# An attention layer with a gated branch on eight cores: 64-row pairs for the value projections, later first value sums, another order at both ends

## The chip, the cores and the metric

The kernel runs on all 8 cores of one Trainium2 chip. Each core takes 2048 of the 16384 query rows and computes keys and values of its whole batch element for itself; the cores exchange nothing. The metric is the device time of the slowest core in microseconds.

## The reference

The input x has the shape (2, 8192, 1024). The second normalisation (inside `_L0_attn_ref`) acts on rows that are already normalised.

```python
xn = layernorm(x)
# attention branch, 16 heads of 64, h = layernorm(xn) * ln_scale + ln_bias
c_q, c_kv = h @ w_down_q.T, h @ w_down_kv.T                 # 512 columns each
q, k, v = heads(c_q @ w_up_q.T), heads(c_kv @ w_up_k.T), heads(c_kv @ w_up_v.T)
q, k = rope(q), rope(k)                                     # all 64 columns of a head
s = softmax(q @ k.T / 8) @ v
s = merge(s) @ w_out.T + xn
# gated branch
logits = xn @ router_w.T + router_b
f = xn @ base_w.T + base_b + 2 * lora(xn, softmax(logits))  # 8 experts of rank 8
return x + s * silu(f)
```

## The kernel before

The work of a core is one list of steps, made by `_plan()` before the program is built; every engine then walks the list and issues its own part of each step, in that order. So the list fixes the order on each engine and in each queue, and semaphores do the rest. SP issues most loads and stores, GpSimd the others; each of them also waits in order.

Attention runs over 8 blocks of 1024 keys (b), 8 groups of two heads (g) and 4 chunks of 512 queries (c). One (b, g, c) is a visit, 256 in all; it has 8 tiles of 128 keys, so there are 2048 tiles (i). In blocks 0 and 7 the chunks are the outer loop, else the groups. For each tile the list has `EX` (ScalarE: the exponential of 128x1024 scores, line 872, bf16 to `probs`) and `QK` for the tile after next (TensorE: two 64-row matmuls, one for each head of the group, line 818, into banks 0 to 3). After every odd tile comes `AV` (TensorE: 2 x 16 matmuls, line 842, value sums with a column of ones for the softmax's denominator, into banks 4 and 5). After tile 7 comes `SP` (DVE: the two banks are added to `accU`, line 1005; in block 0 copied, line 1002). The next visit's first AV waits for that.

After every even tile TensorE takes some matmuls of the `units`, the list of `_units()`, each with a due tile (None: before the first scores). A planner (`credit`, `need`) spreads them by due tile. A unit fills one of two banks, 6 or 7, and DVE empties it (step `E`). The units:

- `T` 8 transposes of a normalised x tile (x in `x_ring`, normalised by ScalarE or GpSimd to `h_ring`, lines 901 and 1351); `C`, `CQ` the down projections of a 512-row chunk (8 matmuls of 512 columns each); their first use waits for weights that DVE scales by ln_scale (`BM`, line 950)
- `K`, `Q` the up projections, two halves of 4 matmuls; DVE evicts with the rope's four multiplications (lines 1108 to 1114), then adds (1120, 1122), and SP stores to k_h, q_h (`RS`, line 1257)
- `V` the value projections, 4 matmuls of 128 rows for 128 keys and 8 heads (line 801); DVE copies to `vst`, two buffers for a pair of units each (line 1131), and SP stores to v_h (`VS`, line 1265)
- `RL`, `GT`, `FB` the gated branch, with ScalarE's tanh (`TH`, line 926) and small exponentials (`GE`)
- `AT`, `O` transposes of the divided sums (`NO`, DVE) and the output projection, 8 matmuls; DVE multiplies by the gate and adds what `XA` made ready (line 1181, 1184)

`KL`, `VL`, `QL` are SP's loads of a visit's keys, values and queries (lines 1280, 1293, 1304); in before, KL and VL of a group are issued together once both are stored. `ST` are the statistics of two x tiles, four bn_stats in one go (line 960); `RT` a chain of DVE and ScalarE steps after the last T. `XG` loads x and the stored gate for an output half tile, and `XA` normalises x on GpSimd (line 1395) and then takes two DVE steps (lines 1054, 1056). The last chunk's AT and O come after the last exponential. `hold` and `with_unit` place single steps by hand.

Of the kernel before, what the change touches and what calls it, by code (L numbers as in the profile page):

```python
# [9 lines left out]
ALU = mybir.AluOpType  # L10
# [117 lines left out]

def _units():


    todo = []

# [14 lines left out]

    for t in range(4):
        add(("T", t), None)  # L150
    for j in range(4):
        add(("C", 0, j), None)
    for j in range(4):
        add(("CQ", 0, j), None)
        if j % 2:
            add(("T", 3 + j), None)
            add(("T", 4 + j), None)
    rope("K", 0, 0, None)
    rope("Q", 0, 0, None)
    for t in range(4):  # L160
        add(("V", t, 0), None)
    for m in range(4):
        add(("C", 1, m), None)
    rope("K", 1, 0, None)
    for t in range(4, 8):
        add(("V", t, 0), None)
    kk(0, 1, 16 - 12)
    rope("Q", 0, 1, 16 - 12)
    vv(0, 1, 32 - 12)
    rope("Q", 0, 2, 32 - 12)  # L170
    kk(0, 2, 32 - 12)
    rope("Q", 0, 3, 48 - 12)
    kk(0, 3, 48 - 12)
    for m in range(4):
        add(("CQ", 1, m), 64 - 16)
    for gq in range(4):
        rope("Q", 1, gq, 64 + 16 * gq - 12)
        add(("T", 8 + gq), 64 + 16 * gq - 12)
    for m in range(4):
        add(("CQ", 2, m), 128 - 16)  # L180
    for gq in range(4):
        rope("Q", 2, gq, 128 + 16 * gq - 12)
        add(("T", 12 + gq), 128 + 16 * gq - 12)
        add(("C", 2, gq), 128 + 16 * gq - 12)
    for m in range(4):
        add(("CQ", 3, m), 192 - 16)
    for gq in range(4):
        rope("Q", 3, gq, 192 + 16 * gq - 12)
        add(("T", 16 + gq), 192 + 16 * gq - 12)
        add(("C", 3, gq), 192 + 16 * gq - 12)  # L190
    for b in range(1, NB):
        t0 = 256 * b - 24
# [16 lines left out]
    for j in range(4):  # L209
        add(("GT", j), 1856)  # L210
    for t in range(16):
        add(("FB", t, 0), 1856)
        if t < 12:
            add(("RL", t + 4), 1856)
        add(("FB", t, 1), 1856)
        if 3 <= t < 15:
            add(("GT", t + 1), 1856)
# [3 lines left out]
def _plan():  # L221
# [4 lines left out]
    names = [u for u, _ in todo]  # L226
    done_in_plan = set()
    later = {}
    nrope = {}
    for u in names:  # L230
        if u[0] in ("Q", "K") and u[3] == 0:
# [4 lines left out]
            ("ST", 4): 22, ("LN", 4): 25, ("H", 8): 28, ("H", 9): 32,  # L236
            ("X", 12): 34, ("ST", 5): 36, ("X", 13): 38, ("LN", 5): 39}


    with_unit = {("C", 0, 1): [("ST", 2)], ("C", 0, 2): [("LN", 2)],  # L240
                 ("C", 0, 3): [("NM", 2), ("H", 4)],
# [1199 lines left out]
```

## Time and profile before

| | us |
|---|---|
| median of 3 runs | 2192.91 (2191.35 to 2196.38) |
| the profiled execution | 2200.55 |
| its span on the slowest core (core 6) | 2198.9 |
| spans of the 8 cores | 2181.5 to 2198.9 |
| granted TensorE clock of the cores | 0.976 to 0.981 of 2.4 GHz |
| ScalarE busy, share of the span | 1954.5, 89% |
| TensorE matmuls busy (pipelined) | 1945.1, 88% |
| DVE busy | 912.1, 41% |

The trace is of the slowest core. An engine's busy share tells little by itself here, since both ScalarE and TensorE are near 90%; what matters is, in each stretch of the span, whether ScalarE runs exponentials without a break, and if not, which wait stands at the end of the break.

### The profile page before, as it was taken

To read this page: it belongs to the slowest core of one execution; us is meant where nothing else is said; L and a number is where in the kernel's file an instruction comes from. 1 tells how busy PE (TensorE), PEld (TensorE's weight loads), DVE (VectorE), ACT (ScalarE), POOL (GpSimd) and SP (SyncE) were. 2 spreads that over 40 slices of the span, in tenths; PEclk is the share of its full clock that TensorE was granted. 3 is DMA by queue.
4 is the path that set the end of the run, shared out by engine and by line. 5 is a ranking of instruction groups with operands and counts; after the bars stand their busy time and mean duration, and the time that the engine had idled before them with its cause. 6 is when DMAs were issued, how large, how long until landed. Compare 5 with 4: busy or idle time off the path is not lost.

```text
span 2198.9 us, 60462 instructions; the slowest of 8 cores (2181.5 to 2198.9 us)
## 1 busy us (share of the span) xinstructions
PE 1945.1 (88%) x23299; PEld 975.6 (44%) x23664; DVE 912.1 (41%) x1627; ACT 1954.5 (89%) x2201; POOL 316.9 (14%) x144
## 2 busy tenths in 40 slices
PE   3668998999999999999999999999998888986996
PEld 2224444444444444444444444444444444443443
DVE  4556444433444343334434333433432222234566
ACT  3147897999999999999999999999999999996993
POOL 0013122014003101400320130010000000014232
PEclk9889999999999999999999999999999999998998
DMA  7544447332223223222322322233221221245663
GB/s 212 129 132 148 135 148 172 110 94 88 70 77 102 81 71 88 84 79 79 105 69 68 92 86 70 72 76 110 72 70 57 81 81 59 86 125 175 191 200 112
DMA packets 159268, 228.56 MB, mean 104 GB/s; under 512 B 14096, under 2 KB 104208, under 8 KB 157584
## 3 DMA queue, kind: packets, MB, share of 16 engines
q1 hardware_dynamic: 153552, 204.96, 32.2%
q0 software_dynamic: 5440, 19.70, 3.6%
q8 instruction: 200, 3.28, 0.6%
q14 instruction: 76, 0.62, 0.1%
HBM read 171.95 MB, written 59.24 MB: 105 GB/s over the span
## 4 chain that ended last, share of the span: by engine, by line
PE 60%; ACT 17%; DVE 9%; issue 8%; DMA 4%; SPq 1%; POOL 1%; DVEq 0%; another core or an unknown queue 0%; POOLq 0%; ACTq 0%
PE ps L818 22%; PE ps L842 19%; PE ps L801 18%; ACT probs L872 15%; DVE bst L960 2%; DMA ckv<-g_h 1%; DMA k_r<-k_h 1%; DVE accU L1005 1%; DVE rope L1112 1%; DVE rope L1114 1%; PE ps L754 1%; ACT wdkv L926 1%; DVE rope L1122 1%; POOL wkv L1395 1%; SPq L1197 1%
## 5 line engine op out<-in xcount | busy, mean ns | idle before, releaser
L872 ACT ACTIVATE probs<-ps 128x1024 bf16<-128x1024 f32 x2048 | 1913.0, 1125 | 164.9 <-PE ps L818 160.8
L818 PE MATMUL ps<-q_r,k_r 64*128 64x512 bf16 x4096 | 807.1, 388 | 59.7 <-ACT probs L872 33.8
L842 PE MATMUL ps<-v_r,probs 128*128 128x65 bf16 x16384 | 681.8, 194 | 61.2 <-DVE accU L1005 52.1
L842 PEld LDWEIGHTS ps<-v_r,probs 128*128 128x128 bf16 x16384 | 560.3, 98 | 298.1 <-issue 298.1
L818 PEld LDWEIGHTS ps<-q_r,k_r 64*128 64x128 bf16 x4096 | 215.2, 93 | 528.9 <-issue 474.0
L1351 POOL TENSOR_SCALAR h_r<-x_r,st,rr 128x1024 bf16<-128x1024 f32 x56 | 214.8, 3836 | 1168.8 <-PE ps L754 1073.9
L1005 DVE TENSOR_TENSOR accU<-ps,accU 128x520 f32<-128x520 f32 x224 | 156.4, 698 | 328.1 <-PE ps L842 327.4
L1131 DVE CAST vst<-ps 128x512 bf16<-128x512 f32 x128 | 88.1, 691 | 249.3 <-PE ps L801 193.0
L801 PE MATMUL ps<-wkv,ckv 128*128 128x512 bf16 x439 | 136.9, 387 | 22.0 <-issue 12.0
L801 PE MATMUL ps<-ckv,wkv 128*128 128x512 bf16 x432 | 136.5, 390 | 16.5 <-issue 10.9
L801 PE MATMUL ps<-xhT,wdkv 128*128 128x512 bf16 x411 | 129.8, 396 | 13.1 <-issue 8.3
L1108 DVE TENSOR_TENSOR rope<-ps,trig 128x512 bf16<-128x512 f32 x80 | 55.3, 691 | 132.1 <-PE ps L801 107.8
L1112 DVE TENSOR_TENSOR rope<-ps,trig 128x512 bf16<-128x512 f32 x80 | 55.1, 689 | 104.2 <-PE ps L801 91.4
L1097 DVE TENSOR_SCALAR ckv<-ps,vecs 128x512 bf16<-128x512 f32 x64 | 47.9, 749 | 121.4 <-PE ps L801 83.1
L1395 POOL TENSOR_SCALAR wkv<-wdu,st,own 128x512 f32<-128x512 f32 x32 | 73.6, 2303 | 133.5 <-DMA ckv<-g_h 129.0
L1382 POOL DMA_DIRECT2D g_h<-wdkv x32 | 17.3, 540 | 473.3 <-DVE wdkv L1061 473.3
L960 DVE BATCH_NORM_STATS2 bst<-x_r 128x6 f32<-128x512 f32 x128 | 78.9, 678 | 0.0
L801 PE MATMUL ps<-wdu,xhT 128*128 128x512 bf16 x208 | 67.4, 383 | 11.5 <-issue 5.9
L801 PE MATMUL ps<-x_r,xhT 128*128 128x512 bf16 x223 | 65.9, 401 | 11.8 <-DVE xhT L1174 6.3
L754 PE MATMUL ps<-ident,h_r 128*128 128x128 bf16 x512 | 48.8, 226 | 28.1 <-ACT h_r L901 21.8
L1081 DVE COPY xhT<-ps 128x1024 bf16<-128x1024 bf16 x64 | 44.0, 688 | 53.0 <-PE ps L754 52.7
L801 PEld LDWEIGHTS ps<-wkv,ckv 128*128 128x128 bf16 x512 | 32.8, 98 | 72.5 <-issue 66.5
(82 smaller groups left out, 794.8 us busy)
## 6 DMA issues: line engine op xcount, KB each, us to landing
x_r<-xb SPq DMA_DIRECT2D x64, 512.0 KB, 4.3
q_r<-q_h SPq DMA_DIRECT2D x256, 128.0 KB, 3.7
v_r<-v_h SPq DMA_DIRECT2D x112, 264.0 KB, 4.6
k_r<-k_h SPq DMA_DIRECT2D x112, 256.0 KB, 4.5
v_h<-vst SPq DMA_DIRECT2D x64, 264.0 KB, 3.1
k_h<-rope SPq DMA_DIRECT2D x128, 128.0 KB
g_h<-wdkv POOLq DMA_DIRECT2D x32, 256.0 KB, 2.3
wdu<-xb SPq DMA_DIRECT2D x32, 256.0 KB, 4.0
```

Of the source, the lines that this page charges most:

```text
L754: return e.transpose(bank_bf(b)[:, 128 * n:128 * (n + 1)], h_ring(unit[1])[:, 128 * n:128 * (n + 1)], ident[:, :])
L801: return e.matmul(bank(b), lhs, rhs, start=first, stop=last)
L818: mm = e.matmul(bank(2 * (i % 2) + h), k_r[64 * h:64 * (h + 1), ko:ko + 128], q_r[64 * h:64 * (h + 1), qo:qo + 512], start=True, stop=True)
L842: mm = e.matmul(bank(4 + h)[:, 65 * q:65 * (q + 1)], probs[:, po + 128 * q:po + 128 * (q + 1)], v_r[:, vo:vo + 65], start=(k == 0 and q == ...
L872: ins = e.activation(probs[:, p:p + 1024], ps[:, s:s + 1024], AF.Exp, scale=0.125)
L960: ins = e.bn_stats(bst[:, 12 * j + 6 * q:12 * j + 6 * q + 6], x_ring(t)[:, 512 * q:512 * (q + 1)])
L1005: e.tensor_tensor(dst, src, dst, ALU.add).then_inc(sem["spl"], 1)
L1108: e.tensor_tensor(rope[:, 0:512], bank(b), cos, ALU.mult)
L1112: e.tensor_tensor(rope[:, 1024:1536], bank(b), sin, ALU.mult)
L1131: e.tensor_copy(bass.AP(vst, 16 * VP * (n % 2) + 2 * VP * (t % 2), [[32 * VP, 128], [4 * VP, 4], [VP, 2], [1, 64]]), bank(b).rearrange("p ...
L1351: e.tensor_scalar(h_ring(t), x_ring(t), st[:, 2 * t:2 * t + 1], rr[:, t:t + 1], ALU.subtract, ALU.mult).then_inc(sem["hD"], 1)
L1395: e.tensor_scalar(ep_buf(2, n), ep_buf(0, n), st[:, 2 * t:2 * t + 1], own[:, 32 + t:33 + t], ALU.subtract, ALU.mult).then_inc(sem["xnD"], 1)
```

## The change

- Every V unit with a due tile over 64 (all of blocks 1 to 7) takes banks 6 and 7 together: of each of its four 128-row matmuls the first 64 rows go to bank 6 and the last 64 to bank 7, as two 64-row matmuls; DVE's eviction is a `reduce_sum` over the two banks. The planner ends a step at the border of such a unit.
- The AV steps of a visit come after tiles 2, 3, 5 and 7 instead of 1, 3, 5 and 7; units come after the other four.
- `ST` is split into one step for each x tile, `RT` into four steps; these, `GM` and `XA` are put at tiles 0 to 4 of a visit (`slot`). XG and XA of the first output tiles: XG eight tiles earlier, XA every five tiles.
- The beginning has a new order, with more in front of the first scores (K of the second head groups and two more V units); Q and K halves are woven with V, C, CQ and T units; KL and VL are issued each for itself; the loads of w_uq and w_uv come after two more x tiles.
- Due tiles: blocks 1 to 7 start 6 tiles later, the gated branch is due at 1842 instead of 1856, chunk 2's output 6 tiles earlier.
- The last chunk's output is split: heads 0 to 7 (`lo`) are divided, transposed and projected (4 matmuls for each half tile) in the last 32 tiles and added to what XA made; heads 8 to 15 (`NH`, `AH`, `CH`, `OH`, `EH`) come after the last exponential, with ScalarE copying the transposes, and eight banks for the eight output half tiles.

```diff
+def paired(todo):
+    return {unit for unit, due in todo
+            if unit[0] == "V" and due is not None and due > 64}
...
+    for unit in ([("C", 0, j) for j in range(4)] +
+                 [("CQ", 0, 0), ("CQ", 0, 1), ("T", 4), ("T", 5),
+                  ("CQ", 0, 2), ("CQ", 0, 3)] +
+                 [("K", 0, 0, 0), ("T", 6), ("K", 0, 0, 1), ("T", 7),
+                  ("C", 1, 0), ("Q", 0, 0, 0), ("C", 1, 1), ("Q", 0, 0, 1),
+                  ("C", 1, 2), ("C", 1, 3),
+                  ("K", 1, 0, 0), ("V", 0, 0), ("K", 1, 0, 1)] +
+                 [("V", t, 0) for t in range(1, 8)] +
+                 [("K", 0, 1, 0), ("V", 0, 1), ("K", 0, 1, 1), ("K", 1, 1, 0),
+                  ("V", 1, 1), ("K", 1, 1, 1)]):
+        add(unit, None)
+    for unit in weave(halves("Q", 0, 1), [("V", 2, 1), ("V", 3, 1)]):
+        add(unit, 5)
+    for unit in weave(halves("K", 0, 2) + halves("K", 1, 2) +
+                      halves("Q", 0, 2),
+                      [("V", t, 1) for t in range(4, 8)]):
+        add(unit, 32 - 12)
+    for unit in halves("Q", 0, 3) + weave(
+            [("CQ", 1, m) for m in range(4)],
+            halves("K", 0, 3) + halves("K", 1, 3)):
+        add(unit, 48 - 12 if unit[0] != "CQ" else 48)
...
-        t0 = 256 * b - 24
+        t0 = 256 * b - 18
...
+    with_unit = {("T", 3): [("BM", 0), ("ST", 2, 0), ("ST", 2, 1), ("LN", 2),
+                            ("NM", 2), ("WC", "dq"), ("WC", "uk"), ("H", 4)],
+                 ("C", 0, 2): [("BM", 1)],
+                 ("C", 0, 3): [("ST", 3, 0), ("ST", 3, 1), ("LN", 3),
+                               ("WC", "uq"), ("WC", "uv")]}
...
+    def slot(n):
+        while n % 8 in (5, 6, 7):
+            n += 1
+        return n
...
-        if i % 2:
-            add(("AV", i // 2))
+        if k in (2, 3, 5, 7):
+            add(("AV", i // 2 if i % 2 else i // 2 - 1))
...
-                                later.setdefault(i + 10 + n, []).append(("XG", n))
-                                later.setdefault(i + 17 + n, []).append(("XA", n))
+                            later.setdefault(i + 2 + n, []).append(("XG", n))
+                            later.setdefault(slot(i + 9 + 5 * n), []).append(
+                                ("XA", n))
...
+                if (pos > at and pos < len(todo) and
+                        (unit in pairs or todo[pos][0] in pairs)):
+                    break
...
+    for j in range(2):
+        add(("NH", j))
+    for j in range(2):
+        add(("AH", j))
+        add(("CH", j))
+    for n in range(24, 32):
+        add(("OH", n))
+        add(("EH", n))
+        add(("OS", n))
...
+            if unit in pairs:
+                e.matmul(bank(6), lhs[0:64], rhs[0:64],
+                         start=first, stop=last)
+                return e.matmul(bank(7), lhs[64:128], rhs[64:128],
+                                start=first, stop=last)
...
+            elif kind == "EH":
+                n = step[1]
+                y = ep_buf(1, n)
+                if n == 24:
+                    e.wait_ge(sem["loD"], 8)
+                e.wait_ge(sem["ohM"], n - 23)
+                chain(e.scalar_tensor_tensor(y, bank(HI_BANK[n - 24]), 0.5, y,
+                                             ALU.mult, ALU.mult))
+                e.tensor_tensor(y, y, ep_buf(2, n), ALU.add
+                                ).then_inc(sem["comb"], 1)
...
+                            e.reduce_sum(
+                                dst, bass.AP(ps_t, 3072,
+                                             [[4096, 128], [128, 4], [64, 2],
+                                              [1, 64], [512, 2]]), axis=AX.X
+                                ).then_inc(sem["unitE"], 1)
...
                 e.wait_ge(sem["unitE"], unit_done(("T", 4 * cc + 3)))
+                if cc < 2:
+                    e.wait_ge(sem["QK"], 8 * cc + 4)
```

## Rows read from the trace of the kernel before

**Rows 1.** Stages, exponentials alone: us, ScalarE busy (count), granted clock, DMA share, GB/s.

```profile
97.10:186.40 89.30, 46.73 (x49) 0.87 0.47 131
186.40:420.40 234.00, 200.86 (x209) 0.97 0.54 145
420.40:1638.80 1218.40, 1181.09 (x1282) 0.99 0.29 82
...
1892.90:2162.80 269.90, 241.66 (x257) 0.96 0.55 164
2162.80:2198.90 36.10, 0.02 (x1) 0.81 0.27 98
```

**Rows 2.** Waits, 420.4 to 1638.8 us, of TensorE and ScalarE: total, times, longest.

```profile
PE ps L842 <- DVE accU L1005: 29.8, 29, 2.6
...
ACT probs L872 <- PE ps L818: 28.1, 39, 2.3
```

**Rows 3.** Timeline of block 2: start, us, engine, line, operation, count [idle before <- releaser].

```profile
721.79 2.46 DVE L960 BATCH_NORM_STATS2 bst<-x_r 128x6 f32<-128x512 f32 x4
...
725.82 0.64 PE L842 MATMUL ps<-v_r,probs 128*128 128x65 bf16 x16 [2.44 <-DVE accU L1005]
...
726.83 1.94 ACT L872 ACTIVATE probs<-ps 128x1024 bf16<-128x1024 f32 x2 [2.21 <-PE ps L818]
...
802.30 0.65 PE L842 MATMUL ps<-v_r,probs 128*128 128x65 bf16 x16 [0.98 <-DVE accU L1005]
```

**Rows 4.** Timeline of TensorE, among V units, and two score pairs in a row.

```profile
822.72 0.39 PE L818 MATMUL ps<-q_r,k_r 64*128 64x512 bf16 x2
...
823.04 0.60 PE L801 MATMUL ps<-wkv,ckv 128*128 128x512 bf16 x2
...
823.58 0.39 PE L818 MATMUL ps<-q_r,k_r 64*128 64x512 bf16 x2
...
823.90 0.66 PE L842 MATMUL ps<-v_r,probs 128*128 128x65 bf16 x16
...
1968.47 0.61 PE L818 MATMUL ps<-q_r,k_r 64*128 64x512 bf16 x4
```

**Rows 5.** Timeline of ScalarE among V units; stage of all engines (PE, PEld, DVE, ACT, POOL).

```profile
819.60 25.77 ACT L872 ACTIVATE probs<-ps 128x1024 bf16<-128x1024 f32 x28 [0.66 <-PE ps L818]
...
420.40:1638.80 1218.40, 1142.45 (x14170) 576.31 (x14393) 477.50 (x835) 1185.86 (x1333) 162.87 (x48) 0.99 0.29 82
```

**Rows 6.** The page's groups, DVE: operation, count | busy us, mean ns | idle before.

```profile
L1131 DVE CAST vst<-ps 128x512 bf16<-128x512 f32 x128 | 88.1, 691 | 249.3 <-PE ps L801 193.0
...
L1112 DVE TENSOR_TENSOR rope<-ps,trig 128x512 bf16<-128x512 f32 x80 | 55.1, 689 | 104.2 <-PE ps L801 91.4
```

**Rows 7.** Timeline of the beginning: first CQ, K store, K load.

```profile
46.93 5.74 PE L801 MATMUL ps<-xhT,wdu 128*128 128x512 bf16 x15 [3.95 <-DVE wdu L950]
...
84.40 1.11 SPq L1257 DMA_DIRECT2D k_h<-rope  x2
...
90.85 0.32 SPq L1280 DMA_DIRECT2D k_r<-k_h  x1
```

**Rows 8.** Waits, 97.1 to 186.4 us, of DVE for stores from vst.

```profile
DVE vst L1131 <- DMA v_h<-vst: 16.4, 2, 8.4
```

**Rows 9.** Timeline of block 7, around the longest wait.

```profile
1981.48 15.11 POOL L1395 TENSOR_SCALAR wkv<-wdu,st,own 128x512 f32<-128x512 f32 x6 [1.31 <-DMA ckv<-g_h]
...
1999.38 1.04 PE L842 MATMUL ps<-v_r,probs 128*128 128x65 bf16 x16 [16.36 <-DVE accU L1005]
```

**Rows 10.** Timeline after the last exponential.

```profile
2165.37 1.23 DVE L1019 TENSOR_TENSOR xhT<-accU,recs 128x1024 bf16<-128x1024 f32 x1
...
2175.69 6.51 PE L801 MATMUL ps<-x_r,xhT 128*128 128x512 bf16 x16 [6.34 <-DVE xhT L1174]
...
2187.84 7.07 PE L801 MATMUL ps<-x_r,xhT 128*128 128x512 bf16 x31 [0.56 <-DVE ckv L1181]
...
2195.88 0.69 DVE L1184 TENSOR_TENSOR ckv<-ckv,wkv 128x512 f32<-128x512 f32 x1
```

More of the change, by code:

```diff
@@ L181, in _units @@
     for gq in range(4):
-        rope("Q", 2, gq, 128 + 16 * gq - 12)
-        add(("T", 12 + gq), 128 + 16 * gq - 12)
-        add(("C", 2, gq), 128 + 16 * gq - 12)
+        for unit in weave(halves("Q", 2, gq),
+                          [("T", 12 + gq), ("C", 2, gq)]):
+            add(unit, 128 + 16 * gq - 12)
     for m in range(4):
@@ L275, in soon @@
             add(step)
+            stored.add(step)
         else:
@@ L303, in finish @@
                 add(("WC", "dkv"))
-            if unit[1] == 3:
-                add(("BM", 0))
-                add(("WC", "dq"))
+                add(("WS", 1))
+                add(("TG", 1))
             if unit[1] == 63:
-                add(("RT",))
+                for n, what in enumerate(("RT", "RA", "RU", "RB")):
+                    later.setdefault(slot(now + 4 * n + 2), []).append((what,))
                 for i in range(4):
@@ L632, in build_nc @@
             who = step[1]
-        if who is not None:
+        if who in pairs:
+            bank_of[who] = 6
+            bank_had[who] = units[uidx[who] - 1]
+            had[6] = had[7] = who
+            busy |= {6, 7}
+        elif who is not None:
             b = next(b for b in order if b not in busy)
@@ L641, in build_nc @@
             freed = step[1:]
-        if freed is not None:
+        if freed in pairs:
+            busy -= {6, 7}
+        elif freed is not None:
             busy.remove(bank_of[freed])
@@ L751, in unit_matmul @@
             b = bank_of[unit]
-            first, last = n == 0, n == COUNT[kind] - 1
+            first, last = n == 0, n == count(unit) - 1
             if kind == "T":
@@ L856, in tensor_program @@
                     mm = unit_matmul(unit, n)
-                if hi == COUNT[unit[0]]:
+                if hi == count(unit):
                     mm.then_inc(sem["unitM"], 1)
+            elif kind == "AH":
+                j = step[1]
+                e.wait_ge(sem["aoD"], 17 + j)
+                for n in range(8):
+                    mm = e.transpose(
+                        bank_bf(4 + j)[:, 128 * n:128 * (n + 1)],
+                        ao_hi(j)[:, 128 * n:128 * (n + 1)], ident[:, :])
+                mm.then_inc(sem["ahM"], 1)
+            elif kind == "OH":
+                n = step[1]
+                t, hf = divmod(n, 2)
+                j = (t - 12) // 2
+                e.wait_ge(sem["aohD"], 2 if HI_BANK[n - 24] == 5 else j + 1)
+                if n == 28:
+                    e.wait_ge(sem["unitE"], len(units))
+                for k in range(4):
+                    mm = e.matmul(
+                        bank(HI_BANK[n - 24]),
+                        aoT_hi(j)[:, 512 * (t % 2) + 128 * k:
+                                  512 * (t % 2) + 128 * (k + 1)],
+                        wout[:, 1024 * (4 + k) + 512 * hf:
+                             1024 * (4 + k) + 512 * hf + 512],
+                        start=(k == 0), stop=(k == 3))
+                mm.then_inc(sem["ohM"], 1)
     def scalar_program(e):
```

325 lines of the change are left out of this document (183 added, 142 removed).

## Prediction

> **What bounds the kernel now.** I read the stage table of the exponentials first [rows 1]. It cuts the span where the reader can see a change of character: 97.1 us before the first exponential, two stages of block 0, blocks 1 to 5, block 6, block 7, and 36.1 us after the last one. The 2048 exponentials of ScalarE cannot overlap each other; in blocks 1 to 5 they cover 1181.1 of 1218.4 us, 0.92 us each, so there ScalarE is the bound and only 37 us are not exponentials. In the first stretch of block 0 they cover 46.7 of 89.3 us, in the second 200.9 of 234.0, in block 7 241.7 of 269.9. So the time to be had lies in the two ends, in block 0, in block 7, and in 37 us spread over the middle. Next I read who waited for whom inside these stages, because an idle ScalarE says only that something else was late.
>
> In blocks 1 to 5 ScalarE waited 28.1 us for the score matmuls (line 818), and TensorE waited 29.8 us, 29 times, in front of the value sums (line 842) for DVE's addition to accU (line 1005) [rows 2]. It is one chain: a visit's first value sums reuse the PSUM banks that DVE empties at the end of the visit before; TensorE is in order, so the next scores wait behind them. The timeline shows what makes DVE late [rows 3]: four bn_stats in one piece, 2.46 us at 721.79, lie ahead of the addition, the value sums wait 2.44 us and the exponential 2.21 us.
>
> **The change part by part.** The sums are made against the profiled execution (2200.55 us, of which 2198.9 are the span); it stands 0.35% above the median of 2192.91, and at the end I scale by 2192.91/2200.55.
>
> *Value projections as pairs.* 112 of the 128 V units (blocks 1 to 7) turn from four 128-row matmuls into four pairs of 64-row ones. Scores are such pairs already, and two score pairs in a row take 0.61 us where one takes 0.39 [rows 4], so a second pair costs 0.22 us, as much as one 128-row matmul adds (0.60 for two, one of them 0.38 to 0.39). The number of columns streamed costs nothing more. What is removed is the switching of row groups: from a score pair to the next 128-row matmul 0.32 us pass (822.72 to 823.04), and two V matmuls hold the next score pair for 0.54 us (823.04 to 823.58), 0.10 us more than 2 x 0.22 in each case [rows 4]. In a two-tile cycle two of four switches go: 0.2 us of TensorE. But 28 exponentials in this stretch took 25.77 us, 0.92 each [rows 5], the mean of the whole stage: ScalarE is not waiting there, so the 0.2 us buys slack and no time. The price is at the eviction: a copy of 0.69 us becomes a reduction over 1024 elements. No row shows one that reads two banks; the nearest are the copy (0.69, if it went by outputs) and a multiplication with 1024 results (1.23) [rows 6, 10]; I take 1.23, since twice the elements take nearly twice the time in these two. DVE is busy 477.5 of the 1218.4 us of blocks 1 to 5 [rows 5], so 112 x 0.54 = 60 us hide in its idle time. What is not free is that a unit holds both banks: the next V unit starts only when the reduction is over. With two pairs per step a unit ends at a step after which TensorE usually has two score pairs and one set of value sums to do, 0.32 + 0.66 + 0.32 = 1.3 us [rows 4], against 1.23 us and the signalling. Where a unit ends in tile 0 of a visit, the next may start one tile later, with only 0.32 us between: about 0.9 us of wait, of which a tile's slack (0.92 less 0.32) swallows 0.6. If a quarter of 112 boundaries is of this kind it costs 28 x 0.3 = 8 us; if all those of a bad phase are, 20. Taken: 0, from 5 us gained to 20 lost.
>
> *First value sums one tile later, statistics in halves, RT in four steps.* The first value sums of a visit move from its tile 1 to its tile 2, so DVE has 0.92 us more for the addition; a wait like the 0.98 us at 802.30, behind rope evictions [rows 3], vanishes, and bn_stats now come as 1.23 us halves at tiles 0 to 4 of a visit, away from the addition. RT, which chains ScalarE and DVE four times in one place, is spread in the same way. Of the 28.1 us that ScalarE waited and the slow start after each wait I take 22 off (8 if most waits only move to the longer reductions, 30 at most). What is late next there is ScalarE itself.
>
> *New order of the beginning.* K10 is no longer behind four V units, C1 is woven with Q00, and the scaling of wdq comes before the last C of chunk 0: TensorE's wait of 3.95 us before CQ [rows 7] goes and the K10 store should be issued some 10 us earlier than 84.40. From there to the first exponential 12.7 us pass (store, then load from 90.85) [rows 1, 7], and these stay. But four V units, K01, K11 and two more V units now stand in front of the first scores, and they write through two vst buffers: on SP the KL waits for the K store now stand ahead of the V stores, and the V evictions wait for these. In block 0 DVE waited 16.4 us in two places for just such stores [rows 8]. Counting 4 x 1.3 us of K evictions, 1.7 us of rope sums, 10 V evictions and two store waits of 5 us after 74 us, I get 94. Taken: 3 us gained (12 if the stores land at once, 6 lost if each takes the 8 us of block 0). Of what else moves there, the loads of w_uq and w_uv go behind two x tiles on SP, needed only 20 us later; the stores of xhT wait for 4 and 12 scores on GpSimd, with nothing behind them but h tiles held back to tile 28; the sums of beta wait on TensorE for ScalarE's copy of wdq, with the last C behind them, which DVE's scaling outlasts. I cost these at nothing.
>
> *Block 0, first 48 tiles.* K01, K11 and two V units (24 matmuls) are now done when it begins, and the 16.4 us of vst waits have less reason, since these V units are spread between rope halves. What TensorE must do in the 48 tiles: 24 cycles of 0.32 + 0.32 + 0.66 + 0.1 = 1.4 us are 34 us, and 112 matmuls x 0.22 are 25 us: 59 against the 89.3 us measured [rows 1]. The rope evictions, four multiplications of 0.69 us for two halves [rows 6], do not all hide with two banks, so I go two thirds of the way: 22 us (8 to 32). For the rest of block 0 (234.0 us) the same matmuls remain; later value sums and woven halves give 5 (12 gained to 4 lost).
>
> *Block 6.* The gated part is due 14 tiles earlier, so it shares its cycles with a little more work: 1 us lost (3 gained to 4 lost).
>
> *Block 7.* From 1981.48 GpSimd took 15.11 us for six normalisations that DVE awaited one after another; the addition to accU stood behind them and the value sums waited 16.36 us [rows 9]. Now these DVE steps (XA) come every five tiles (4.6 us) instead of every tile, against 2.5 us of GpSimd each, and their loads eight tiles earlier: 17 us gained (6 if the first ones still wait for loads, 18 at most). Against it, 36 matmul places of the last chunk's first eight heads move into the last 32 tiles, and chunk 2 is due six tiles earlier: about 4.5 per cycle there, 1.4 + 4.5 x 0.22 = 2.4 us against 1.84, 15 cycles: 7 us lost (2 to 12).
>
> *Tail.* After the last exponential 36.1 us pass: DVE waits for GpSimd, 16 matmuls take 6.51 us at 0.4 us each, the clock granted being 0.81 in this stage, and the last 31 take 7.07 us [rows 1, 10]. Now half the heads are left: value sums, the addition, reciprocal and half multiplications to 4 us, transposes and ScalarE's copy to 6, the first output group to 7.6, then eight pairs of DVE operations of 0.69 us with a chained wait, 1.5 us each, and 2.4 us to the end as now (the last operation starts at 2195.88 [rows 10]): about 22. That is 14 gained (10 to 16).
>
> **Sum.** -3 - 22 - 5 - 22 + 0 + 1 - 17 + 7 - 14 = -75 us: 2125.5, scaled 2118. All good ends together give 2067, all bad ones 2207.
>
> **The rivals.** (a) The beginning gives nothing: SP, in order, waits for K and V stores so often that first scores and the first 48 tiles stay where they are. For it, the 16.4 us [rows 8]; against it, 24 matmuls fewer. Time: 2118 + 25 = 2143. (b) The pairs take back the 20 us: about 2138. (c) The change does less than it says in DVE's order: the reductions, 0.54 us longer, delay the additions as the statistics did, and the 22 us fall to 8: 2132. (d) All stalls vanish and the exponentials close up in block 0 too: 2090. (e) Slower than before: the reduction reads two banks, 2048 bytes apart, at half the rate, 2.46 us. Then each V boundary holds TensorE for 2.46 + 0.2 - 1.3 = 1.4 us, 0.8 beyond the slack, at 112 units 90 us: 2208. It decides from about 2.4 us per reduction on. Against it stands the 1.23 us row, which reads f32 with steps [rows 10].
>
> The Trainium skill speaks for (e) in kind: TensorEngine Tiling, section PSUM Bottleneck, says that tiling speeds up TensorE but not the emptying of PSUM, and VectorE: DVE Perf Modes, section Rules for kernel authors, calls the reduction the slowest operation and says to expect one element per cycle. At that page's 0.96 GHz 1024 elements would be an estimate of 1.07 us, and the sum would stay as it is; no row here shows a reduction.
>
> **How the numbers follow.** Forecast 0.60; (a) 0.14, (b) 0.07, (c) 0.07, (d) 0.08, (e) 0.04. The ends of the terms, not all at once, spread the forecast by about 25 us to each side; with (a) to (d) the range is 2085 to 2158. What a measurement of this kernel can tell from no change is about 0.2%, 4 us. Faster 0.94 (all but (e) and the far end of the bad terms), within 0.2% 0.02, slower 0.04.
>
> **What would show it.** First exponential near 94 us; tile 48 near 160 instead of 186; TensorE's wait for accU in blocks 1 to 5 under 12 us and no piece of 2.5 us; no 16 us wait after 1981; the reduction near 1.23 us; TensorE's waits for the V eviction under 10 us in all; 22 us after the last exponential. The prediction is wrong if the reduction takes over 2 us, if waits for vst or for v_h stores grow, or if the last 32 tiles take over 45 us.

## The result and the profile after

The changed kernel takes 2175.18 us (median; 2173.95 to 2175.76), 0.9918 of the kernel before on the same chip (95% interval 0.9901 to 0.9936). It is faster, but by 17 us and not by the 75 forecast, and the time lies above the forecast range. In the profiled executions the slowest core's span falls from 2198.9 to 2173.2 us (core 4). Comparisons of times leave out executions in which one die ran at a lower clock; the profiles of the two experiments on block 6 are of such executions, and only their cores 4 to 7, the other die, are read.

The stages of the kernel after, exponentials alone, cut as in [rows 1], with block 6 as its fourth line: us, ScalarE busy (count), granted clock, DMA share, GB/s.

```profile
103.20:171.00 67.80, 46.27 (x48) 0.99 0.63 178
171.00:410.70 239.70, 200.21 (x209) 0.95 0.52 143
410.70:1622.90 1212.20, 1180.04 (x1282) 1.00 0.28 83
1622.90:1883.40 260.50, 242.99 (x258) 0.98 0.21 68
1883.40:2148.80 265.40, 241.83 (x257) 0.97 0.57 171
2148.80:2173.20 24.40, 0.00 (x0) 0.78 0.22 86
```

| stage | before | after | measured | forecast |
|---|---|---|---|---|
| to the first exponential | 97.1 | 103.2 | +6.1 | -3 |
| block 0, first 48 tiles | 89.3 | 67.8 | -21.5 | -22 |
| rest of block 0 | 234.0 | 239.7 | +5.7 | -5 |
| blocks 1 to 5 | 1218.4 | 1212.2 | -6.2 | -22 |
| block 6 | 254.1 | 260.5 | +6.4 | +1 |
| block 7 | 269.9 | 265.4 | -4.5 | -10 |
| tail | 36.1 | 24.4 | -11.7 | -14 |
| sum | 2198.9 | 2173.2 | -25.7 | -75 |

The first 48 tiles and most of the tail came as forecast. The other 47 us of the difference lie in five places, and the biggest single one is the middle. There the wait of [rows 2] has gone and another has taken its place. Waits of TensorE and ScalarE after, 410.7 to 1622.9 us: total, times, longest.

```profile
PE ps L887 <- DVE vst L1289: 28.4, 38, 1.4
...
ACT probs L986 <- PE ps L908: 25.3, 32, 2.1
```

No wait for accU is left, but TensorE now waits 28.4 us for the reduction of a pair (line 1289), nearly as long in all as it did for the addition (29.8), and ScalarE's 25.3 us hardly differ from the 28.1 before. One such place in the timeline (start, us, engine, line, operation, count [idle before <- releaser]): V 18 ends in tile 0 of a visit, V 19 starts in tile 1.

```profile
620.98 0.39 PE L908 MATMUL ps<-q_r,k_r 64*128 64x512 bf16 x2
621.29 1.23 DVE L1289 TENSOR_REDUCE vst<-ps 128x512 bf16<-128x1024 f32 x1
...
622.66 0.37 PE L887 MATMUL ps<-wkv,ckv 64*128 64x512 bf16 x1 [1.29 <-DVE vst L1289]
...
623.74 1.94 ACT L986 ACTIVATE probs<-ps 128x1024 bf16<-128x1024 f32 x2 [1.07 <-PE ps L908]
```

Both banks are held until the 1.23 us of the reduction are over; TensorE has one score pair to do in that time and waits 1.29 us, its only pause from 620 to 625 us, and the exponential of tile 4 is 1.07 us late. The reduction itself costs what was forecast (1.23 us); the page's group of it, with the busy time and the mean duration in ns:

```profile
L1289 DVE TENSOR_REDUCE vst<-ps 128x512 bf16<-128x1024 f32 x112 | 137.1, 1224 | 198.2 <-PE ps L889 197.6
```

### The profile page after: what moved, and what is told of

Its sections match the earlier page's. It is cut to its first block, busy times and chain, and to the rows that moved or that the text cites. A ratio compares the mean times of both kernels' runs of the same rounds, so it can differ in the third digit from the quotient of the medians.

```text
span 2173.2 us, 61537 instructions; the slowest of 8 cores (2163.3 to 2173.2 us)
## 1 busy us (share of the span) xinstructions
PE 1925.0 (89%) x23833; PEld 982.3 (45%) x24112; DVE 981.8 (45%) x1649; ACT 1956.1 (90%) x2203; POOL 311.1 (14%) x144
## 4 chain that ended last, share of the span: by engine, by line
PE 47%; ACT 32%; DVE 9%; issue 8%; DMA 2%; SPq 0%; DVEq 0%; POOL 0%; another core or an unknown queue 0%; ACTq 0%; POOLq 0%
ACT probs L986 30%; PE ps L908 16%; PE ps L932 15%; PE ps L891 11%; PE ps L887 3%; DVE vst L1289 3%; DMA k_r<-k_h 1%; DVE accU L1124 1%; DVE bst L1081 1%; DMA ckv<-g_h 1%; ACT wdkv L1046 1%; DVE rope L1262 1%; DVE rope L1264 1%; PE ps L839 0%; DMA ident<-ident_bf 0%
## 5 line engine op out<-in xcount | busy, mean ns | idle before, releaser
L1289 DVE TENSOR_REDUCE vst<-ps 128x512 bf16<-128x1024 f32 x112 | 137.1, 1224 | 198.2 <-PE ps L889 197.6
L887 PE MATMUL ps<-wkv,ckv 64*128 64x512 bf16 x448 | 131.7, 378 | 39.0 <-DVE vst L1289 31.3
L889 PE MATMUL ps<-wkv,ckv 64*128 64x512 bf16 x448 | 133.2, 382 | 0.0
L887 PEld LDWEIGHTS ps<-wkv,ckv 64*128 64x128 bf16 x448 | 36.0, 94 | 77.5 <-issue 59.7
L891 PEld LDWEIGHTS ps<-ckv,wkv 128*128 128x128 bf16 x512 | 32.8, 98 | 71.8 <-issue 64.9
```

The source lines that it names most:

```text
L887: e.matmul(bank(6), lhs[0:64], rhs[0:64], start=first, stop=last)
L889: return e.matmul(bank(7), lhs[64:128], rhs[64:128], start=first, stop=last)
L891: return e.matmul(bank(b), lhs, rhs, start=first, stop=last)
L1289: e.reduce_sum(dst, bass.AP(ps_t, 3072, [[4096, 128], [128, 4], [64, 2], [1, 64], [512, 2]]), axis=AX.X).then_inc(sem["unitE"], 1)
```

## The experiments

Stage times are those of the slowest core's trace unless a range or a mean over the cores is given. Each kernel is the kernel after with one edit, except where it says otherwise.

**Pairs off.** `paired` gives an empty set, so all V units are 128-row matmuls evicted by a copy.

```diff
-    return {unit for unit, due in todo
-            if unit[0] == "V" and due is not None and due > 64}
+    return set()
```

> The changed kernel with all V units as before: one bank, 128-row matmuls, copied at eviction. Theory 1 (a V unit that ends in tile 0 of a visit makes the next one, in tile 1, wait for the reduction; in the changed kernel's trace 25 such borders cost 1.1 us each): about 25 us faster than the changed kernel, 2150, ratio to before 0.981. Theory 2 (the pairs are not at fault; DVE's load is): within 4 us of 2175, ratio 0.992.

Measured: 0.9813 of before (0.9750 to 0.9876). Blocks 1 to 5 take 1184.7 us on every core (1184.6 to 1184.7), 27.5 less than with pairs. The rest of block 0, in which the V units of block 1 are done, falls from 236.7 to 232.7 us (means of the cores); the other stages stay within 2 us. The stage of all engines there (PE, PEld, DVE, ACT, POOL), and below it ScalarE's wait:

```profile
408.30:1593.00 1184.70, 1171.77 (x14410) 576.19 (x14409) 483.50 (x845) 1180.41 (x1332) 162.36 (x48) 1.00 0.28 85
```

```profile
ACT probs L985 <- PE ps L907: 0.5, 1, 0.5
```

ScalarE is busy for 1180.4 of 1184.7 us. So the other edits took all that there was to take, 33.7 us, and the pairs gave 27.5 of it back. They could not have gained anything here: TensorE has work for 1171.8 us without them, and still ScalarE waits 0.5 us.

**No pair in tile 1 after a unit that ended in tile 0**, and **pairs with a short eviction** (DVE copies bank 6 alone, which leaves bank 7's half of the sum out). Both test whether the wait above is the whole price.

```diff
+    ended = [None]
...
+            ended[0] = now
...
+                if (k == 1 and sub == 0 and ended[0] == i - 1 and
+                        (unit in pairs or todo[pos - 1][0] in pairs)):
+                    break
```

> The changed kernel with one rule more in the planner: after a unit that ended in tile 0 no pair starts in tile 1 (nor another unit after a pair). Pairs, banks and reductions are as they are. Theory 1: 20 to 25 us faster than the changed kernel, about 2152, ratio 0.982, and TensorE's waits for the V eviction fall from 28 to under 5 us in blocks 1 to 5. Theory 2: no difference, 2175; if every border costs something, 2170.

```diff
-                            e.reduce_sum(
-                                dst, bass.AP(ps_t, 3072,
-                                             [[4096, 128], [128, 4], [64, 2],
-                                              [1, 64], [512, 2]]), axis=AX.X
+                            e.tensor_copy(
+                                dst, bank(6).rearrange(form, g=4, h=2)
```

> The changed kernel with pairs, but DVE copies bank 6 alone (0.69 us) instead of adding the two banks (1.22 us); the second half of each V sum is left out of the result. If the length of the reduction is the cause, half of the wait at each of the 25 borders goes: 0.5 of 1.1 us, 12 to 14 us, 2162, ratio 0.986. If the holding of both banks matters and not the length: 2175 less 4 at most. If DVE's total load is at fault: also 2160 or less, but then the gain shows at all tiles, not at the 25 borders.

Measured: 0.9863 (0.9833 to 0.9893) and 0.9817 (0.9798 to 0.9836); blocks 1 to 5 take 1199.3 and 1192.8 us. Waits of the first in that stage, then of the second:

```profile
PE ps L892 <- DVE vst L1294: 16.9, 42, 0.8
```

```profile
PE ps L887 <- DVE vst L1289: 9.7, 19, 0.7
...
ACT probs L986 <- PE ps L908: 7.3, 18, 1.2
```

The copy takes 691 ns on the same borders as the reduction's 1224. Of the 27.5 us, 19.4 (1212.2 - 1192.8) therefore hang on the length of the eviction, and 8.1 on the rest of what a pair is: two banks held, and steps that end at its border. DVE's shorter work in all is not the reason: of the 18 us between the kernel after and the copy (means of the cores), 15 lie in front of the exponentials of tile 4, where the border of tiles 0 and 1 is felt. Moving the start away from tile 1 gained 12.9 us only: the wait there goes, but 42 others of 0.4 us each remain, nearly all where a unit ended in tile 4 of a visit and the next starts in tile 6, which is also too near for a 1.22 us eviction. That expectation, a price paid at one kind of border, held for half.

**Before, with pairs alone.** The kernel before, with `paired`, the two banks and the reduction; its units start at tiles 0, 2, 4 and 6, so the end of one and the start of the next are always at least two tiles apart.

```diff
+            if unit in pairs:
+                e.matmul(bank(6), lhs[0:64], rhs[0:64], start=first, stop=last)
+                return e.matmul(bank(7), lhs[64:128], rhs[64:128],
+                                start=first, stop=last)
...
+                            e.reduce_sum(
+                                dst, bass.AP(ps_t, 3072,
+                                             [[4096, 128], [128, 4], [64, 2],
+                                              [1, 64], [512, 2]]), axis=AX.X
+                                ).then_inc(sem["unitE"], 1)
```

> The kernel before with nothing but the pairs (112 V units in two banks, the reduction, and the planner's step that ends at their border). Its units come after even tiles, two tiles apart, so no border lies one tile apart. Theory 1: 0 to 6 us slower than before, 2192 to 2198, ratio 1.000 to 1.003. If any border costs 0.25 us or more: 28 us or more slower, 2220, ratio 1.013. As the prediction's first sentence on the pairs had it (slack and no time): 2192.

Measured: 1.0104 (1.0082 to 1.0125), 23 us slower, with blocks 1 to 5 at 1239.1 us instead of 1218.4. The first expectation, 0 to 6 us, fell clearly; the second, 28 or more, is nearer. Waits in that stage:

```profile
PE ps L865 <- DVE accU L1028: 36.6, 27, 2.9
PE ps L820 <- DVE vst L1160: 20.9, 69, 0.7
...
ACT probs L895 <- PE ps L841: 42.9, 54, 3.2
```

Two tiles apart a pair still waits 0.3 us, 69 times, and the longer DVE work delays the additions to accU: 36.6 us against 29.8 [rows 2]. ScalarE's wait grows by 14.8 us. The granted clock falls to the 1.2 GHz level ten times in that stage, five times before, and what this adds is not separated from the waits. This is the forecast's rival (c), in the kernel where the first value sums still come at tile 1.

**Which edit took the accU wait.** Both on the kernel without pairs: the value sums back at tiles 1, 3, 5 and 7, or the statistics back in one piece.

```diff
-        if k in (2, 3, 5, 7):
-            add(("AV", i // 2 if i % 2 else i // 2 - 1))
+        if i % 2:
+            add(("AV", i // 2))
```

> The changed kernel without pairs (2158.5 us; its blocks 1 to 5 take 1184.7 us and TensorE waits for no addition to accU there), with the value sums put back to the tiles 1, 3, 5, 7 of a visit. Theory: the sums one tile later gave the additions their time; with them back TensorE waits for accU again and blocks 1 to 5 take 1205 to 1218 us, the kernel 2180 or more. Rival: the halves of the statistics, away from the addition, did it; then blocks 1 to 5 stay within 1184 to 1192 us and the kernel at 2158 to 2166.

```diff
-        if now is not None and step[0] == "ST":
-            later.setdefault(slot(now + 1 + 2 * step[2]), []).append(step)
-        elif now is None and step in hold:
+        if now is None and step in hold:
```

> The changed kernel without pairs, with the statistics of two x tiles back in one piece at the place where they stood before (four bn_stats together, 2.5 to 2.7 us of DVE, behind the unit that asks for them). Theory: the later sums alone take away most waits for accU, and blocks 1 to 5 stay within 1184 to 1192 us, the kernel at 2158 to 2166. Rival: the statistics in one piece were what made the additions late; then blocks 1 to 5 take 1200 us or more and the kernel 2174 or more. If both this and the run with the early sums lie between, each edit does a part.

Measured: 0.9833 (0.9799 to 0.9868) and 0.9787 (0.9759 to 0.9815); blocks 1 to 5 take 1197.3 and 1193.2 us (1184.7 with both edits). TensorE's wait for the addition with early sums, then with whole statistics:

```profile
PE ps L931 <- DVE accU L1123: 12.4, 17, 1.0
```

```profile
PE ps L929 <- DVE accU L1121: 7.2, 5, 1.9
```

Each edit alone takes most of the 33.7 us (21 and 25); they overlap, the third case of the second expectation. Whole statistics lose 8.5 us here and win some 6 in the rest of block 0 (226.5 instead of 232.7 us, means of the cores); in that stage ScalarE waits 4.2 us for the statistics of one pair of x tiles, and with whole ones it does not. The kernel as a whole is no slower with them.

**The beginning.** First the order on SP: the K load goes behind the first V stores; then the extra K and V units go behind the first scores again.

```diff
-        loads(0)
+        if ("VS", 1, 0) in stored:
+            loads(0)
```

> The changed kernel with one edit in the order of the beginning: loads are put in only once the store of V 0 and 1, second half, is in the order, so that on SyncE the first waits for the K store stand behind the V stores and not ahead of them. Theory: in the changed kernel the V stores are issued at 84.09 us, behind the load that waits for the K store of 78.32; DVE then waits 7.34 us for them, and K10 and the first scores follow; with the V stores ahead the first exponential starts near 98 us instead of 103 and the kernel takes 2170 us (0.9895 of before). Rival: what is late is the work in front of the first scores (K01, K11, six V units), and the first exponential stays at 102 to 104 us, the time at 2175.

```diff
-                 [("V", t, 0) for t in range(1, 8)] +
-                 [("K", 0, 1, 0), ("V", 0, 1), ("K", 0, 1, 1), ("K", 1, 1, 0),
-                  ("V", 1, 1), ("K", 1, 1, 1)]):
+                 [("V", t, 0) for t in range(1, 8)]):
         add(unit, None)
+    for unit in [("K", 0, 1, 0), ("V", 0, 1), ("K", 0, 1, 1), ("K", 1, 1, 0),
+                 ("V", 1, 1), ("K", 1, 1, 1)]:
+        add(unit, 4)
```

> The changed kernel with K 0 1, K 1 1 and V 0 1, V 1 1 (24 matmuls, 6 evictions) put behind the first scores again, due by tile 4. Theory: what the new beginning put in front of the first scores is what made them late: the first exponential comes at 92 to 95 us instead of 100 to 104, and the first 48 tiles take the 8 to 10 us back (76 to 78 instead of 68), so that tile 48 and the whole stay where they are (2175). Rival: the work behind the first scores hides in the idle time of block 0's start; the first 48 tiles stay under 72 us and the kernel takes 2167 or less.

Measured: 0.9906 (0.9881 to 0.9931) and 0.9939 (0.9918 to 0.9960). The beginning of the kernel after, timeline:

```profile
78.32 1.10 SPq L1426 DMA_DIRECT2D k_h<-rope  x2
...
83.18 0.81 SPq L1449 DMA_DIRECT2D k_r<-k_h  x2
84.09 9.71 SPq L1434 DMA_DIRECT2D v_h<-vst  x4
...
88.17 1.29 DVE L1295 CAST vst<-ps 128x512 bf16<-128x512 f32 x2 [7.34 <-DMA v_h<-vst]
...
89.01 3.57 PE L891 MATMUL ps<-wkv,ckv 128*128 128x512 bf16 x8 [7.01 <-DVE vst L1295]
```

As expected, SP waits in front of the K load and the V store behind it is late. But with the V store ahead of it, the slowest core waits just as long (timeline of that kernel, core 5):

```profile
78.67 1.76 SPq L1435 DMA_DIRECT2D v_h<-vst  x2
...
87.43 1.29 DVE L1296 CAST vst<-ps 128x512 bf16<-128x512 f32 x2 [7.45 <-DMA v_h<-vst]
```

The buffer is free 8.8 us after the store was issued, with q loads and a K load issued in between; on core 0 of the same run the same wait is 4.03 us and the first exponential comes at 94.9. Over the cores the first exponential is at 100.0 us in the mean, 102.2 in the kernel after, and the slowest core keeps 102.5. And a wait of 7.01 us costs more than itself: the eight matmuls behind it take 3.57 us, 0.43 each instead of 0.22, with the granted clock at 0.51 from 89 to 94 us, the 1.2 GHz level.

Less work in front of the first scores brings them to 94.0 us (91.6 to 95.1 over the cores), and the first 48 tiles take it back: stages up to tile 48 and from there to the end of block 0,

```profile
94.00:177.00 83.00, 46.54 (x49) 0.93 0.57 166
177.00:414.80 237.80, 199.84 (x208) 0.94 0.49 143
```

so tile 48 starts at 177.0 instead of 171.0. Without the extra work the new order does bring the forecast's 94 us. The work moved ahead costs 9 us there and saves 15 behind the first scores (83.0 against 67.8), net 6; the other 6 of the 21.5 us (83.0 against 89.3) come from what else changed there. The expectation had the two sides equal. The 9 us are the work and not the store wait: on the slowest core of this run (core 3) DVE still waits 8.2 us for a store from vst, and the eight matmuls behind it again take 3.57 us.

**The wait in the rest of block 0.** It is one wait for a K load, ahead of the scores of tile 216; in the kernel before it was 7.5 us, at the same tile.

```profile
PE ps L908 <- DMA k_r<-k_h: 11.9, 1, 11.9
```

GpSimd issues four 512 KB loads of the gate's weights together, just ahead (before, the last three at 356.54 us):

```profile
339.10 0.60 POOL L1505 DMA_DIRECT2D wdu<-base_w_p  x1
...
340.23 1.60 POOL L1505 DMA_DIRECT2D wdu<-base_w_p  x3
```

The edit makes each load wait for the scores at its own place in the list.

```diff
+        scores = 0
         for step in plan:
             kind = step[0]
+            if kind == "QK":
+                scores = step[1] + 1
...
                 if name == "base":
                     e.wait_ge(sem["unitM"], unit_done(("Q", 3, 3, 1)))
+                    e.wait_ge(sem["QK"], scores)
```

> The changed kernel, but GpSimd issues each of the four loads of the gate's weights (base_w_p) only when the scores of its place in the order (tiles 199, 215, 231 and 247) are done, where it now issues all four together at 339 to 340 us. Theory: these four loads delay the K load that the scores of tile 215 wait for (11.9 us, one visit of 20.7 us); spaced, that wait falls under 6 us and the rest of block 0 from 239.7 to some 232 us, the kernel to 2167 (0.9885 of before). Rival: the K load is late because its store is late, whatever else is on the queues; then the wait stays at 10 to 12 us and the time at 2173 to 2175.

Measured: 0.9864 (0.9831 to 0.9897). The stage takes 228.8 us instead of 239.7, and the waits are

```profile
PE ps L908 <- DMA k_r<-k_h: 2.5, 2, 2.1
```

From issue to landing the weight loads now take 8.0 us (median), 18.5 when issued together. Loads on GpSimd's queue thus held up a load on SP's by nine us. The Trainium skill has the rule for it (DMA: Bandwidth & Descriptors, section Issuing engines are not separate DMA queues): whichever engine starts them, all transfers run on the same 16 DMA engines. These two runs agree, 11.9 against 2.5 us.

**Block 7 and the tail.** XG four tiles after the output group instead of ten; then the last chunk's first eight heads behind the last exponential.

```diff
-                later.setdefault(now + 10, []).append(("XG", n + 8))
+                later.setdefault(now + 4, []).append(("XG", n + 8))
```

> The changed kernel, but in the output part the load XG for a normalisation is asked for 4 tiles after the output group that frees its buffer instead of 10. Theory: at the end of block 7 GpSimd waits for these loads (9.81 us ahead of two normalisations from 2124.21), DVE waits for GpSimd and the exponentials for DVE; six tiles earlier are 5.5 us, so the last four visits (10.9, 9.5, 16.0 and 11.8 us) lose most of their 17 us of excess: block 7 takes 253 instead of 265 us and the kernel 2163 (0.987 of before). Rival: the excess is the work that the new due times put there (TensorE's transposes and output groups, DVE's evictions), not the wait; then block 7 stays above 262 us and the time at 2172 to 2175.

```diff
                 if unit[:2] == ("O", 0) and i < ready[0] + 18:
                     break
+                if unit[-1] == "lo":
+                    break
```

> The changed kernel, but the transposes and output groups of the last chunk's first eight heads stay behind the last exponential, as the whole chunk did before the change. Theory: these units are what makes the last four visits of block 7 long (10.9, 9.5, 16.0 and 11.8 us): they fall to 36 us or less in all, from 48, and what follows the last exponential grows from 24.4 to about 36 us; the time stays within 3 us of 2175, so the tail in two parts gains nothing. Rival: the visits are long for the work of chunk 2 alone, due six tiles earlier; then they stay at 45 us or more and the kernel takes 2183 or more.

Measured: 0.9912 (0.9889 to 0.9935), no change: block 7 takes 263.1 to 267.7 us over the cores (265.0 to 268.0 after), and GpSimd still waits 21.9 us for the loads in the last four visits (22.7 after). But DVE waits for none of its normalisations in those visits, in either kernel, and in the whole of block 7 that wait falls from 12.1 us to none without a gain. So the rival stands, it is the work. The second: 0.9936 (0.9912 to 0.9960). Block 7 and tail of it:

```profile
1884.40:2138.10 253.70, 240.85 (x257) 0.99 0.57 178
2138.10:2177.50 39.40, 0.02 (x1) 0.86 0.14 54
```

The last two visits fall from 16.0 and 11.8 us to 7.2 and 8.7, block 7 by 11.7 us, and the tail grows by 15.0. So doing half the output early is worth 3 us, not the 14 less 7 that I put down: almost all that leaves the tail comes back ahead of the last exponential. The first two of the four long visits stay at 10.9 and 9.5 us. What the work looks like in the visit of 16 us (kernel after, timeline):

```profile
2124.21 4.65 POOL L1566 TENSOR_SCALAR wkv<-wdu,st,own 128x512 f32<-128x512 f32 x2 [9.81 <-DMA ckv<-g_h]
...
2127.01 1.07 DVE L1206 TENSOR_TENSOR wkv<-wkv,wdu 128x512 f32<-128x512 f32 x1
2128.01 0.68 DVE L1346 SCALAR_TENSOR_TENSOR wdu<-ps,ckv 128x512 f32<-128x512 f32 x1
...
2128.84 0.58 PE L843 MATMUL ps<-ident,xhT 128*128 128x128 bf16 x4 [2.39 <-DVE wdu L1346]
...
2131.40 1.02 ACT L986 ACTIVATE probs<-ps 128x1024 bf16<-128x1024 f32 x1 [4.64 <-PE ps L908]
```

TensorE waits 2.39 us for DVE's eviction (line 1346). DVE itself does not pause there: the divided sums, the addition to accU and the two steps of an XA (line 1206 is the second) stand ahead of that eviction in its order. The matmuls after it run at 1.2 GHz (granted clock 0.53 from 2128 to 2132 us).

**Block 6.** Two edits, on an open point: GE and GM at their old distance from RL, and the gated part due at 1856 again.

```diff
-            later.setdefault(now + 5, []).append(("GE", unit[1]))
-            later.setdefault(slot(now + 9), []).append(("GM", unit[1]))
+            later.setdefault(now + 6, []).append(("GE", unit[1]))
+            later.setdefault(now + 8, []).append(("GM", unit[1]))
```

> The changed kernel with the gate steps GE and GM back at 6 and 8 tiles behind their RL unit, as before the change (now 5 and 9, and GM only in tiles 0 to 4 of a visit). Theory: GM (three DVE operations) now stands right ahead of the eviction of a transposed gate that TensorE waits for (1.69 us from 1715.16, then exponentials 1.45 us apart while the score pairs take 0.61 us instead of 0.39); with GM elsewhere block 6 takes 254 to 257 us instead of 258 to 260, and the kernel 2171. Rival: it is the gated part's due time, 14 tiles earlier; then block 6 stays at 258 to 260 and the time at 2175.

```diff
-    FFN_DUE = 1842
+    FFN_DUE = 1856
```

> The changed kernel with the gated part (GT, FB, RL units) due at tile 1856 again, as before the change, and not at 1842. Theory: this due time makes block 6 longer; with it back, block 6 takes 253 to 256 us instead of 258 to 260, block 7 gains 1 to 3 us of work, and the kernel takes 2171 to 2174. Rival: other parts of the change (the split of RT, the order of DVE's steps) do it; then block 6 stays at 258 or more and the time at 2175.

Measured: 0.9887 (0.9868 to 0.9906) and 0.9974 (0.9960 to 0.9988). On cores 4 to 7 block 6 takes 258.3 to 258.7 and 257.4 to 259.1 us, where the same four cores have 258.3 to 260.5 after and 254.2 before. Neither edit brings the 254 us back. The first moved the slow spot (visit 24 falls from 10.3 to 8.5 us, visit 29 grows from 9.2 to 10.1). The second showed something else: with the old due time block 7 takes 277.1 to 278.0 us on these cores instead of 265.2 to 268.0, and three visits near its start take 11.3, 13.8 and 8.9 us (7.3, 7.3 and 7.7 after), so the earlier gated part, which I had priced at 1 us lost, is worth about 11 in block 7.

What such a slow spot in block 6 is made of (kernel after, timeline):

```profile
1716.41 0.22 DVE L1318 COPY h_r<-ps 128x128 bf16<-128x128 bf16 x1
...
1716.88 0.38 PE L891 MATMUL ps<-wdu,xhT 128*128 128x512 bf16 x1 [1.69 <-DVE h_r L1318]
...
1718.11 0.39 PE L908 MATMUL ps<-q_r,k_r 64*128 64x512 bf16 x2
...
1719.27 0.61 PE L908 MATMUL ps<-q_r,k_r 64*128 64x512 bf16 x2
```

Three DVE steps of the gate stand ahead of a 0.22 us copy that TensorE waits for; the wait is 1.69 us, and soon after it a score pair takes 0.61 us instead of 0.39 (granted clock 0.52 from 1718.5 to 1722). Such stretches at 1.2 GHz account for about half of the stage's loss. In the kernel after, the five cores with one of them (mean granted clock 0.993) take 258.3 to 258.6 us, the one with two (0.987) 259.7, the two with three (0.980) 260.5; before, the seven cores with none take 254.1 to 254.4 and the one with one 255.0. So each costs about 1 us, and the slowest core had three after and none before. With one stretch the old due time gives 257.4 and 257.6, so that edit is worth about 1 us here.

**A better version.** Pairs off, statistics in one piece, weight loads spaced; then the gate steps back as well.

> A candidate: the changed kernel without pairs, with the statistics in one piece (2149.6 us as measured), and the four weight loads spaced as above. Expected: 2142 us (0.975 of before) if the spacing takes 6 us or more off the wait for the K load; 2149 if not.

> The candidate (pairs off, statistics in one piece, weight loads spaced) with the gate steps back as well: 2138 us (0.974 of before) by the theory above, 2141 by the rival.

Measured: 0.9762 (0.9731 to 0.9793) and 0.9730 (0.9710 to 0.9750). Both beat the kernel after (0.9918). The second takes 2137 to 2141 us. What the gate steps add is not shown, as the two intervals overlap.

## Why the prediction was wrong

- **The sign, the first 48 tiles (-21.5 for -22), the reduction's duration (1.224 for 1.23 us) and the end of the accU wait held.** The tail's 24.4 us were near the 22 forecast. The match of the first 48 tiles is in part luck: two thirds of the 30 us between 89.3 and 59 are 20 and not 22, and the two thirds were a guess.
- **Pairs, the largest miss.** The step that failed is "28 x 0.3 = 8 us", taken at 0 in the sum, with 5 us gained to 20 lost as the range. The count was good: the list has 25 such borders in blocks 1 to 5, and 24 exponentials of a tile 4 start over 0.8 us late, for 28 borders. The price was not: these 24 cost 26.3 us of ScalarE, 1.1 each. I had the wait at 0.9 us (1.29 in the timeline above) and let a tile's slack of 0.6 swallow most of it; but TensorE has no other pause there, since the unit that ended and the one that starts both put their matmuls into the tiles around the border. The forecast's own sign, under 10 us of waits for the V eviction, read 28.4. The pairs cost 27.5 us in blocks 1 to 5, 19.4 of it through the eviction's length, and some 4 us more in the rest of block 0. Rival (b) named this, with 20 us and a chance of 0.07. That "ScalarE is not waiting there, so the 0.2 us buys slack and no time" was right and was the reason to expect no gain.
- **Later sums and split statistics: undersized, in our favour.** 22 taken, 33.7 measured without pairs: ScalarE ends up with 0.5 us of waits. [Rows 2] showed 28.1 us of waits. The other 5.6 are not split up, but in the trace before the clock fell to the 1.2 GHz level five times in this stage, each within 2 us of the end of a wait of TensorE of 2.4 to 2.7 us; without pairs it never falls there. Both edits do it, each most of it alone. So the -6.2 us of the stage are -33.7 and +27.5.
- **The beginning.** 3 us gained was taken, "6 lost if each takes the 8 us of block 0" was the bad end, and 6.1 lost it was. The sum was wrong as it stands: 74 + 5.2 + 1.7 + 10 x 0.69 + 10 is 97.8 us and not 94, so its terms gave no gain. What came was one store wait of 7.3 us, not two of 5, then five us at the lower clock, and 24 matmuls with their evictions in front of the scores, undersized: without these the first exponential came at 94.0, with a store wait of 8.2 us still in front. The 16.4 us of [rows 8], two waits of some 8 us, were the nearest row and belonged in the sum, not in the range.
- **Rest of block 0.** "Later value sums and woven halves give 5" failed as a sum. Less the wait for the K load, the stage is 226.4 us before, 225.7 after, 222.4 without pairs, and 217.1 without pairs and with whole statistics (means of the cores). So what else changed gave some 9 us, and the split statistics (5) and the pairs (3), for which the forecast has no term in this stage, took them back. And the wait itself, which I had not named, grew by 4.4 us.
- **Block 7 and tail.** XA's stall went, as forecast (the 25.7 us visit is gone), partly through the gated part's earlier due time. The extra output matmuls cost 11.7 us, not 7, the bad end being 12: besides TensorE's work there is DVE's, whose order puts other steps ahead of the evictions, and the lower clock after a wait.
- **Block 6**, +6.4 for +1. About 3 us are the three stretches at 1.2 GHz of the slowest core. In the trace ScalarE waits 6.5 us for scores instead of 2.5, and two more tanh steps fall into the stage; why the waits grew, and with them the stretches, is not settled. Pairs and gate steps are excluded as the cause, and the due time gives about 1 us.

The rule cited in the prediction, that tiling speeds up TensorE but not the emptying of PSUM (the Trainium skill, TensorEngine Tiling, section PSUM Bottleneck), is what the runs show, 19.4 of the 27.5 us; the same page's Gotcha 1: PSUM Pressure, that row tiles write to different banks, fits the other 8.1. The estimate of 1.07 us for the reduction falls short: 1.224 measured.

## What to carry to other kernels

Before a change saves time on an engine, ask whether that engine's work ends last in its stage; if not, its saving is slack and its costs elsewhere are the whole effect. When an edit lengthens the emptying of a buffer, look up every pair of neighbouring users of that buffer in the order of work and compare their distance with the new duration: here a next user one tile away waited about 1.2 us, one two tiles away still 0.3 to 0.4 us, and the saved switches bought no time that the runs show. Work that is moved from the tail ahead of the last exponential pays only as far as there are idle slots for all its engines, and the same holds for work moved ahead of the first.

## What the runs showed of the hardware

A wait of TensorE can cost twice: after 7.01 us of idling eight matmuls ran at 0.43 us each instead of 0.22, and after a wait of only 1.69 us score pairs took 0.61 instead of 0.39 us for some 3 us, which made block 6 about 1 us longer each time. The 38 waits for the reduction in blocks 1 to 5, up to 1.4 us, were not followed by this: the mean granted clock there is 1.00. The landing of a store varies between cores that do the same: the V buffer was free 5.4 us after the issue on one core (77.69 to 83.05) and 8.8 on another. And four loads of 512 KB issued at once on GpSimd's queue cost a load on SP's nine us. The mean DMA share of that stage, 0.52, does not show it; from 342 to 364.5 us, until the scores could start, it is 1.0.
